# Graph attention on one core: masks packed as 16-bit halves, four shared PSUM banks instead of two, TensorE's visits in pairs and the tasks between them dealt anew

## The chip, the core and the metric

One core of a Trainium2 chip runs the program. The metric is the device time of one execution in microseconds; the median of several executions is compared. The core has TensorE (PE, matmuls and transposes, writes PSUM), VectorE (DVE), ScalarE (ACT), GpSimd (POOL) and SyncE (SP, which issues most of the DMAs here). PSUM has eight banks of 512 fp32 columns.

## What is computed

Sixteen graphs of 512 nodes with 384 features go through four layers: three of graph attention (GAT, 12 heads of 32) and, as the second, one of masked multi-head attention. Each layer is x = x + layer(relu(layernorm(x)), adj). The change touches the GAT layers:

```python
h = einsum('bnd,ade->bane', feat_in, W); th = tanh(h)
attn_src, attn_dst = einsum(th, w_src), einsum(th, w_dst)
attn = attn_src + swapaxes(attn_dst, 2, 3)
attn = where(attn >= 0, attn, 0.2 * attn)
attn = where(~adj[:, None], -999.0, attn)
attn = softmax(attn, axis=-1)
feat_out = elu(einsum('banm,bame->bane', attn, h) + b)
gate = sigmoid(feat_in @ H_w.T + H_b)
return gate * feat_out + (1.0 - gate) * feat_in
```

The exponential of a sum is written as a product, so a head's softmax weights are (up to factors per node) max(v, u) times the 0/1 mask.

## The kernel before, in words

Every engine runs a program of its own, tied to the others by semaphores. `walk` runs GAT (layer 0), the MHA layer, and then GAT twice (layers 2 and 3) as one section. `gat_periods` lays out a GAT section: `pre`, then one period a graph, then `drain`. In the period of graph i, TensorE does the attention of graph i, the projections of graph i+1, turns back the result of graph i-1 and transposes the normalized input of graph i+2.

- **Visits** v0 to v5 (`attend`): visit v = 2g + half covers a group g of four heads and half of the source nodes, two tiles t. It is 16 matmuls, four at a time side by side in column tiles of 32: the sums `acc` (bank 4) and the denominators `den` (bank 5). It needs the weights `wts[:, v % 2]`.
- **weights(i, s, v)** on VectorE (L1031) makes these with eight instructions: max(vb, ucol) * mask, where the mask lies in PSUM, one bank of fp32 for each tile t. wts has two halves, so the weights of v wait until visit v-2 is done.
- **Tasks** on TensorE (`task`, one bank each): T0 to T2 transpose hn, H0 to H3 multiply by W, HT0 to HT2 transpose h, D multiplies tanh(h) by w_src and w_dst (three column tiles), C turns these to columns, Z0 to Z3 multiply by H_w. ScalarE empties each bank (`empty`): to hnT, hb, thT, `rows` and `vrow`, ucol and dcol, zb. H0 needs T2's result, HT0 those of H, D that of HT2, C that of D.
- **Turning back** (`turn_back`): den and bk0 to bk2 transpose denT and accT of graph i-1, emptied to dens and o1.
- **RING** is the list that sets the order of tasks and gives each its bank. The banks are `ring[pos % 2]`, 6 and 7, and `free_bank` makes a task wait until ScalarE has emptied the one before it in the same bank. Banks 0 to 3 hold the mask.
- `convert_mask` (ScalarE, L768) copies two tiles of the mask, uint8 in SBUF, to two banks as fp32 for half a graph, once the last weights that read them are made. `load_mask` brings the bytes by DMA.
- The rest of a period: on VectorE `stats` (layernorm of graph i+2), `invert_dens` (needs dens), `finish` (ELU and gate of graph i-1, L1043 and L1047, needs `exps` from ScalarE), `dmax` (maximum over D's bank, ahead of the exponentials of `rows` and `vrow`). `vrow` goes to DRAM and comes back in `vb`, spread over the partitions. On GpSimd `scale_o` (two operations on o1 of graph i-1), `rsqrt` (i+2), `result` (i-1), `skip_product` and `skip_sum` (i; L1252, L1257), `add_h`, `values`, `bias_z` (i+1). On ScalarE `normalize` (hn of graph i+2, L709) waits for `skip_sum` of graph i, as both use hn[:, s], and `open_gate` for `bias_z`.
- SP, in a period: `late_v` (the third part of vb), the next mask, `v_to_dram`, `early_v`, the result's store and `load_x`. New weights for the third GAT layer are loaded between two periods, and TensorE waits for them with `new_layer`.

Of the kernel before, what the change touches and what calls it, by code (L numbers as in the profile page):

```python
# [6 lines left out]
F32R = mybir.dt.float32r  # L7
U8 = mybir.dt.uint8
ALU = mybir.AluOpType
# [11 lines left out]
Q = 4  # L21
# [13 lines left out]
RING = (("den", 0), ("H", 0), ("bk", 0), ("bk", 1), ("bk", 2), ("H", 1), ("H", 2), ("H", 3), ("HT", 0), ("HT", 1),  # L35
        ("HT", 2), ("D", 0), ("Z", 0), ("C", 0), ("Z", 1), ("Z", 2), ("Z", 3), ("T", 0), ("T", 1), ("T", 2))
NR = len(RING)

TASK = {key: n for n, key in enumerate(RING[17:] + tuple(k for k in RING[:17] if k[0] not in ("den", "bk")))}
# [24 lines left out]
def program(nc, x, adj, adj_t, gat_w, gat_wsd, gat_bias, wq, wk, wv, wf, mha_bias, mha_bf, out):  # L64
    ctx = ExitStack()
    with ctx:
# [38 lines left out]
        maskb = sb("maskb", [P, 2, NT, N], U8)  # L105
# [35 lines left out]
        mask, acc, den, ring = banks[0:4], banks[4], banks[5], banks[6:8]  # L141
# [106 lines left out]
        def gat_periods(eng, first, layers, pre, period, drain, new_layer, new_hbias):  # L248
# [3 lines left out]
            for layer in range(layers):  # L252
                base = first + layer * B
                period(base + 1, 1, True, 2)
                with eng.Fori(0, B // 2 - 2) as j:
                    for s in range(2):
                        period(base + 2 + j * 2 + s, s, True, 2)
                if layer < layers - 1:
                    period(base + B - 2, 0, True, 2)
                    new_layer(base + B, layer + 1)  # L260
                    period(base + B - 1, 1, True, 2)
                    period(base + B, 0, True, 2)
                    new_hbias(base + B + 1, layer + 1)
# [5 lines left out]
        def bank_of(pos):  # L269
            return ring[pos % 2]  # L270
# [19 lines left out]
        def _(sp):  # L290
            sp.sem_inc(stored, 1)

            def load_mask(s, src):
                sp.dma_start(maskb[:, s], src.rearrange("(t p) n -> p t n", p=P)).then_inc(mask_in[s], 16)

            def gat(first, layers, off):
# [45 lines left out]
                def period(i, s, prev, nxt, k2, k3):  # L342

                    late_v(i, s)
                    if k2 is not None:
                        sp.wait_ge(mask_ready, 2 * i + 2)
                        met(sp)
                        load_mask(s, adj_t[k2])
# [10 lines left out]
                load_mask(0, adj_t[0])  # L359
                load_mask(1, adj_t[1])  # L360
# [6 lines left out]
                for layer in range(layers):  # L367
# [7 lines left out]
                    if layer < layers - 1:  # L375
                        sp.wait_ge(stored, (base + off + 8) * 16 + 1)
                        period(base + 13, 1, 12, True, 15, 0)
                        period(base + 14, 0, 13, True, 0, 1)
                        sp.wait_ge(task_free, (base + B) * NTASK)
                        weights_in(2)  # L380
# [51 lines left out]
        def _(pe):  # L432
# [3 lines left out]

            def free_bank(i, pos, prev):

                p = pos - 2
                while p >= 0 and not prev and RING[p] in BACK:  # L440
                    p -= 2
                if p < 0:
                    p += NR
                    if not (isinstance(i, int) and i < 0):
                        pe.wait_ge(task_free, (i + 1) * NTASK + TASK[RING[p]] + 1)
                    else:
                        pe.wait_ge(task_free, TASK[RING[p]] + 1)
                elif RING[p] in BACK:
                    pe.wait_ge(back_free, (i - 1) * NBACK + BACK[RING[p]] + 1)
                else:  # L450
                    g = i + 2 if RING[p][0] == "T" else i + 1
                    pe.wait_ge(task_free, g * NTASK + TASK[RING[p]] + 1)

            def task(i, s, key, prev, first=False):
# [4 lines left out]
                g = i + 2 if kind == "T" else i + 1  # L459
                if not first or n == 2:  # L460
# [6 lines left out]
                elif kind in "HZ":  # L467
                    cols = slice(0, D) if kind == "H" else slice(D, 2 * D)
                    if key == ("H", 0):
                        pe.wait_ge(task_free, g * NTASK + TASK["T", 2] + 1)  # L470
# [3 lines left out]
                elif kind == "HT":  # L474
                    for t in range(NT):
                        if t == NT - 1 and n == 0:
                            pe.wait_ge(task_free, g * NTASK + TASK["H", 3] + 1)
# [32 lines left out]
            def turn_back(i, s, key, prev=True, drained=False):  # L510
# [4 lines left out]
                if drained:  # L515
                    if pos >= 2 and pos != 3:
                        pe.wait_ge(back_free, (i - 1) * NBACK + BACK[RING[pos - 2]] + 1)
# [12 lines left out]
            def gat(first, layers, off):  # L530
                def pre(i):
                    if i:
                        pe.wait_ge(m_task_free, B * MT)
                        pe.wait_ge(m_out_read, B * NT + 1)
                    for n in range(KC):
                        task(i - 2, 0, ("T", n), False, True)
                    for key in RING[:17]:
                        if key == ("H", 0):
                            pe.wait_ge(w_in, 32 * (2 if first else 1))
                        if key not in BACK:  # L540
                            task(i - 1, 1, key, False)
                    for n in range(KC):
                        task(i - 1, 1, ("T", n), False)

                def period(i, s, prev, nxt):
                    def tasks(*keys):
                        for key in keys:
# [3 lines left out]
                            elif nxt == 2 or nxt and key[0] != "T":  # L551
# [22 lines left out]
                def new_layer(i, layer):  # L574
                    pe.wait_ge(w_in, 96)

                gat_periods(pe, first, layers, pre, period, drain, new_layer, lambda i, layer: None)
# [118 lines left out]
        def _(act):  # L696
# [15 lines left out]
            def empty(i, s, key):  # L712
# [3 lines left out]
                g = i + 2 if kind == "T" else i + 1  # L716
# [45 lines left out]
            def convert_mask(i, s, half_of, seen):  # L762
# [4 lines left out]
                for t in (2 * half_of, 2 * half_of + 1):  # L767
                    last = nc.scalar.activation(mask[t][:, :], maskb[:, s, t, :], ACT.Copy)  # L768
# [626 lines left out]
```

## Time and profile before

| | us |
|---|---|
| median of 3 runs | 3441.64 (3441.02 to 3446.97) |
| the profiled execution | 3441.07 |
| its span, first to last instruction | 3439.3 |
| PE busy | 3237.9 (94%) |
| DVE busy | 2631.8 (77%) |
| ACT busy | 1773.6 (52%) |
| POOL busy | 1686.9 (49%) |

Busy is the time in which an engine works on an instruction. The ends of matmuls are modelled, and matmuls overlap, so the distance between starts says more than a duration. The first GAT section takes up about the first 785 us, the MHA layer the time to about 1905, the second GAT section with 32 graphs the rest. In a section, v0 of one graph and v0 of the next are the bounds of a period.

### The profile page before, as it was taken

Reading aid. Unit: us, or ns where it says so; the run is one execution under the profiler, and the core shown is the slowest. Engines: PE = TensorE matmul, PEld = TensorE weight load, DVE = VectorE, ACT = ScalarE, POOL = GpSimd, SP = SyncE. Lnnn points to the kernel's source line nnn. Section 1 sums busy time; section 2 is a strip of 40 time slices with the busy share of each in tenths; the row PEclk is TensorE's granted clock in tenths of the full one; section 3 lists DMA queues with packets and bytes.
Section 4 is the critical chain, followed back from the end, with each engine's and each line's share of the span. In section 5 each row is a group of like instructions: output and inputs, shape, how many; then the busy total and the mean of one; then the engine's idle time right before and its main releaser. Section 6 shows DMA issues by size and latency. Waiting matters only on the chain.

```text
span 3439.3 us, 56766 instructions
## 1 busy us (share of the span) xinstructions
PE 3237.9 (94%) x18528; PEld 1535.6 (45%) x18528; DVE 2631.8 (77%) x5099; ACT 1773.6 (52%) x3249; POOL 1686.9 (49%) x924
## 2 busy tenths in 40 slices
PE   6999999986999999999999799999999999999996
PEld 3444444433555555555555344444443444444442
DVE  4888888874667667766666388888888888888886
ACT  3445445434666666656665344454454445545542
POOL 3556556652333333333333245656555565655565
PEclk9999999998999999999999899999999999999998
DMA  2233333212000100110010323332233333223331
GB/s 106 95 117 116 116 116 116 99 61 85 32 32 33 60 31 31 40 53 31 31 49 19 102 108 117 116 115 89 97 107 134 120 117 114 89 96 109 117 105 65
DMA packets 136247, 291.31 MB, mean 85 GB/s; under 512 B 7008, under 2 KB 115936, under 8 KB 117664
## 3 DMA queue, kind: packets, MB, share of 16 engines
q1 hardware_dynamic: 130096, 280.11, 23.6%
q10 hardware_dynamic: 6000, 9.54, 0.8%
q8 instruction: 52, 0.85, 0.1%
q14 instruction: 99, 0.81, 0.1%
HBM read 238.11 MB, written 51.51 MB: 84 GB/s over the span
## 4 chain that ended last, share of the span: by engine, by line
PE 69%; ACT 3%; issue 2%; DVE 1%; DMA 0%; POOL 0%; POOLq 0%; DVEq 0%; SPq 0%; ACTq 0%
PE bank L472 16%; PE bank L502 10%; PE bank L505 10%; PE bank L604 7%; PE bank L637 5%; PE bank L616 5%; PE bank L625 4%; PE bank L647 4%; PE bank L597 4%; PE bank L527 2%; PE bank L466 1%; PE bank L478 1%; ACT hb L723 1%; ACT zb L727 1%; PE bank L482 1%
## 5 line engine op out<-in xcount | busy, mean ns | idle before, releaser
L1031 DVE SCALAR_TENSOR_TENSOR wts<-vb,ucol,bank 128x512 f32<-128x512 f32 x2304 | 1532.5, 738 | 107.4 <-PE bank L505 84.9
L472 PE MATMUL bank<-wcat,hnT 128*128 128x384 f32 x2304 | 820.0, 500 | 10.0 <-ACT hnT L719 1.6
L502 PE MATMUL bank<-wts,negm 128*32 128x512 f32 x4608 | 681.9, 604 | 28.5 <-DVE wts L1031 20.1
L505 PE MATMUL bank<-wts,negm 128*3 128x512 f32 x4608 | 672.8, 596 | 0.0
L472 PEld LDWEIGHTS bank<-wcat,hnT 128*128 128x128 f32 x2304 | 417.1, 191 | 418.5 <-issue 128.9
L1321 POOL TENSOR_SCALAR hn<-ex,rinv 128x512 f32<-128x512 f32 x384 | 265.3, 692 | 666.2 <-DVE rinv L1133 408.0
L1141 DVE COPY wts<-bank 128x512 f32<-128x512 f32 x384 | 260.3, 678 | 171.9 <-PE bank L625 171.5
L913 ACT ACTIVATE ex<-o,nmax 128x512 f32<-128x512 f32 x384 | 275.8, 718 | 154.0 <-DVE nmax L1125 135.1
L1239 POOL TENSOR_TENSOR gate<-zb,zbias 128x1536 f32<-128x1536 f32 x48 | 167.8, 3496 | 353.3 <-ACT zb L727 353.3
L1125 DVE CUSTOM_DVE_ANT_0 o<-bank,negm 128x512 f32<-128x512 f32 x384 | 263.5, 686 | 62.1 <-PE bank L616 43.0
L505 PEld LDWEIGHTS bank<-wts,negm 128*3 128x3 f32 x4608 | 132.5, 86 | 364.5 <-issue 364.5
L616 PE MATMUL bank<-k_parts,q_parts 128*128 128x512 f32 x768 | 274.8, 439 | 15.2 <-DVE nmax L1125 12.2
L1245 POOL TENSOR_TENSOR o<-o,rcp 128x1536 f32<-128x1536 f32 x48 | 133.4, 2780 | 313.6 <-ACT o L759 313.6
L502 PEld LDWEIGHTS bank<-wts,negm 128*32 128x32 f32 x4608 | 137.7, 110 | 319.5 <-issue 286.4
L1262 POOL TENSOR_TENSOR res<-ex,skip 128x1536 f32<-128x1536 f32 x48 | 166.3, 3464 | 212.6 <-DVE ex L1047 212.6
L604 PE MATMUL bank<-hnT,wcat 128*128 128x512 f32 x576 | 262.9, 592 | 1.2 <-ACT hnT L883 1.2
L727 ACT ACTIVATE zb<-bank 128x384 f32<-128x384 f32 x192 | 94.2, 491 | 299.0 <-PE bank L472 299.0
L625 PEld LDWEIGHTS bank<-ident,hn 128*128 128x128 f32 x1536 | 189.8, 141 | 110.1 <-issue 76.4
L625 PE MATMUL bank<-ident,hn 128*128 128x128 f32 x1536 | 231.1, 273 | 3.9 <-DVE wts L1141 1.9
L723 ACT ACTIVATE hb<-bank 128x384 f32<-128x384 f32 x192 | 93.3, 486 | 217.5 <-PE bank L472 217.5
L1011 DVE TENSOR_REDUCE dm<-bank 96x1 f32<-96x512 f32 x48 | 33.0, 688 | 221.1 <-PE bank L482 221.1
L637 PE MATMUL bank<-wts,skip 128*64 128x512 f32 x768 | 175.4, 598 | 0.8 <-DVE wts L1141 0.8
(97 smaller groups left out, 4411.9 us busy)
## 6 DMA issues: line engine op xcount, KB each, us to landing
vb<-vd SPq DMA_DIRECT2D x144, 1024.0 KB, 8.2
out<-res SPq DMA_DIRECT2D x64, 768.0 KB, 9.6
xin<-out SPq DMA_DIRECT2D x44, 768.0 KB, 7.9
maskb<-adj_t SPq DMA_DIRECT2D x48, 256.0 KB, 6.0
res<-out SPq DMA_DIRECT2D x16, 768.0 KB, 4.7
xin<-x SPq DMA_DIRECT2D x14, 768.0 KB, 7.9
maskb<-adj SPq DMA_DIRECT2D x16, 256.0 KB, 6.4
xin<-out ACTq DMA_DIRECT2D x4, 768.0 KB, 6.3
```

The lines of the kernel that those rows point to most:

```text
L472: last = nc.tensor.matmul(bank[:, 0:D], hnT[:, c, n * P:(n + 1) * P], wcat[:, c, cols], start=c == 0, stop=c == KC - 1)
L502: nc.tensor.matmul(acc[32 * q:32 * q + 32, :], vals[:, s, t, Q * g + q, :], wts[:, v % 2, tt, q, :], start=t == 0, stop=t == NT - 1, tile_ ...
L505: last = nc.tensor.matmul(den[32 * q:32 * q + GROUPS, :], dden[:, s, t, Q * g + q, 2 - g:5 - g], wts[:, v % 2, tt, q, :], start=g == 0 and ...
L604: last = nc.tensor.matmul(bank[:, :], w[:, k, c * P:(c + 1) * P], hnT[:, k, :], start=k == 0, stop=k == KC - 1)
L616: last = nc.tensor.matmul(s_ps[u % 2][:, :], q_parts[:, h, t * P:(t + 1) * P], k_parts[:, part, h, :], start=part == 0, stop=part == 1)
L625: last = nc.tensor.transpose(pt_ps[u % 2][:, k * P:(k + 1) * P], probs[:, u % 3, k * P:(k + 1) * P], ident[:, :])
L637: last = nc.tensor.matmul(ctx_ps[64 * a:64 * a + 64, :], mv_tile[:, s, k, h * MD:(h + 1) * MD], probT[:, (s + q) % 2, a, k, :], start=k == ...
L913: nc.scalar.activation(expd[:, r, :], scores[:, r, :], ACT.Exp, bias=nmax[:, r:r + 1], scale=-1.0, accum_out=rsum[:, r:r + 1]).then_inc(m_ ...
L1031: last = nc.vector.scalar_tensor_tensor(out=wts[:, v % 2, tt, q, :], in0=vb[:, Q * g + q, :], scalar=ucol[:, s, t, Q * g + q:Q * g + q + 1 ...
L1125: nc.vector.tensor_tensor_reduce(out=scores[:, r, :], in0=s_ps[u % 2][:, :], in1=negm[:, s, u % NT, :], scale=-1.0, scalar=3e38, op0=ALU.a ...
L1141: nc.vector.tensor_copy(probT[:, (s + q) % 2, h % 2, :, t * P:(t + 1) * P], pt_ps[u % 2].rearrange("p (k n) -> p k n", k=NT)).then_inc(m_p ...
L1321: nc.gpsimd.tensor_scalar(probs[:, r, :], expd[:, r, :], rinv[:, r:r + 1], 1.0, ALU.mult, ALU.mult).then_inc(m_prob_ready, 1)
```

## The change

1. The mask. On the host, the transposed adjacency is laid out as four bytes for each pair of tiles: byte 0 is tile 2*half, byte 2 is tile 2*half+1. ScalarE copies these as int32 to one bank for each half, and VectorE reads a tile as the low or high 16 bits of every word. The mask so takes two banks (0 and 1), and each mask DMA is 512 KB instead of 256 KB.
2. The ring has four banks (2, 3, 6, 7), and `free_bank` looks four positions back.
3. On TensorE v0 and v1 stand together, and v4 and v5. Between them: H2, den, bk0 to bk2, H3, HT0 to HT2; v2, D, v3; Z0, C, Z1 to Z3, T0 to T2; v4, v5; H0, H1. T0 to T2, H0 and H1 (AHEAD) belong to graph i+2.
4. The other engines' order follows. VectorE: stats behind w3, finish behind w5. ScalarE: normalize ahead of Z1, conversions of the mask between Z1 and T0, one copy each. GpSimd: result behind skip_sum and values, add_h last.
5. The weights for the third GAT layer are requested once Z3 has been emptied, in the period before, and awaited only by H0.

```diff
-RING = (("den", 0), ("H", 0), ("bk", 0), ("bk", 1), ("bk", 2), ("H", 1), ("H", 2), ("H", 3), ("HT", 0), ("HT", 1),
+AHEAD = (("T", 0), ("T", 1), ("T", 2), ("H", 0), ("H", 1))
+RING = (("H", 2), ("den", 0), ("bk", 0), ("bk", 1), ("bk", 2), ("H", 3), ("HT", 0), ("HT", 1), ("HT", 2), ("D", 0),
...
-        maskb = sb("maskb", [P, 2, NT, N], U8)
+        maskb = sb("maskb", [P, 2, 2, N, 4], U8)
...
-        mask, acc, den, ring = banks[0:4], banks[4], banks[5], banks[6:8]
+        mask, acc, den, ring = banks[0:2], banks[4], banks[5], (banks[2], banks[3], banks[6], banks[7])
+        mask_words = [m.bitcast(I32) for m in mask]
+        mask_of = [m.bitcast(U16).rearrange("p (n k) -> p k n", k=2) for m in mask]
...
-            return ring[pos % 2]
+            return ring[pos % len(ring)]
...
+                    if next_layer is not None:
+                        sp.wait_ge(task_free, (i + 1) * NTASK + TASK["Z", 3] + 1)
+                        weights_in(next_layer)
...
                     if key == ("H", 0):
+                        pe.wait_ge(w_in, 32 * weights_of[0])
                         pe.wait_ge(task_free, g * NTASK + TASK["T", 2] + 1)
...
                     attend(i, s, 0)
+                    attend(i, s, 1)
                     if not nxt:
                         pe.wait_ge(task_free, (i + 1) * NTASK)
-                    tasks(*RING[0:5])
-                    attend(i, s, 1)
-                    tasks(*RING[5:11])
+                    tasks(*RING[0:9])
                     attend(i, s, 2)
-                    tasks(*RING[11:12])
+                    tasks(("D", 0))
                     attend(i, s, 3)
-                    tasks(*RING[12:15])
+                    tasks(*RING[10:18])
                     attend(i, s, 4)
-                    tasks(*RING[15:16])
                     attend(i, s, 5)
-                    tasks(*RING[16:20])
+                    tasks(*RING[18:20])
...
-                for t in (2 * half_of, 2 * half_of + 1):
-                    last = nc.scalar.activation(mask[t][:, :], maskb[:, s, t, :], ACT.Copy)
-                last.then_inc(mask_ready, 1)
+                nc.scalar.activation(mask_words[half_of], maskb[:, s, half_of, :, :].rearrange("p n b -> p (n b)").bitcast(I32),
+                                     ACT.Copy).then_inc(mask_ready, 1)
...
-                                                              scalar=ucol[:, s, t, Q * g + q:Q * g + q + 1], in1=mask[t][:, :],
+                                                              scalar=ucol[:, s, t, Q * g + q:Q * g + q + 1], in1=mask_of[half_of][:, tt, :],
...
+                    weights(i, s, 2)
+                    if prev:
+                        invert_dens(i - 1)
+                    weights(i, s, 3)
                     if nxt == 2:
                         stats(i + 2, s)
-                    if prev:
-                        invert_dens(i - 1)
-                    weights(i, s, 2)
-                    weights(i, s, 3)
-                    if prev:
-                        finish(i - 1, 1 - s)
                     if nxt:
                         dmax(i, s)
                     weights(i, s, 4)
                     weights(i, s, 5)
+                    if prev:
+                        finish(i - 1, 1 - s)
...
-                    if prev:
-                        result(i - 1, 1 - s, off)
                     skip_product(i, s)
                     skip_sum(i, s)
                     if nxt:
+                        values(i + 1, 1 - s)
+                    if prev:
+                        result(i - 1, 1 - s, off)
+                    if nxt:
+                        bias_z(i + 1, 1 - s)
                         add_h(i + 1, 1 - s)
-                        values(i + 1, 1 - s)
-                        bias_z(i + 1, 1 - s)
```

On TensorE, from behind v3 in a period (L472 is an H or Z task, L487 is C, L502 and L505 are the visits' two kinds, L466 a T), before:

```order
L472 MATMUL bank6<-wcat,hnT 128x384 x3
L487 MATMUL bank7<-ident,rows 128x128 x4
L472 MATMUL bank6<-wcat,hnT 128x384 x3
L502 MATMUL bank4<-wts,negm 32x512 x4
L505 MATMUL bank5<-wts,negm 3x512 x4
L502 MATMUL bank4<-wts,negm 32x512 x4
L505 MATMUL bank5<-wts,negm 3x512 x4
L472 MATMUL bank7<-wcat,hnT 128x384 x3
```

The same place after the change (lines are L490, L505, L483, L520 and L523 now):

```order
L490 MATMUL bank6<-wcat,hnT 128x384 x3
L505 MATMUL bank7<-ident,rows 128x128 x4
L490 MATMUL bank2<-wcat,hnT 128x384 x3
L490 MATMUL bank3<-wcat,hnT 128x384 x3
L490 MATMUL bank6<-wcat,hnT 128x384 x3
L483 MATMUL bank7<-ident,hn 128x128 x4
L483 MATMUL bank2<-ident,hn 128x128 x4
L483 MATMUL bank3<-ident,hn 128x128 x4
L520 MATMUL bank4<-wts,negm 32x512 x4
L523 MATMUL bank5<-wts,negm 3x512 x4
```

Z2, Z3 and the three T moved ahead of v4, and no two tasks that follow each other share a bank.

On VectorE, from the reciprocal in a period to the end of its w5 (L1031 x16 is two visits' weights, L1043 and L1047 are finish, L1011 to L1016 dmax), before:

```order
L1039 RECIPROCAL rcp<-dens 128x48
L1031 SCALAR_TENSOR_TENSOR wts<-vb,ucol,bank 128x512 x16
L1043 SCALAR_TENSOR_TENSOR ex<-ex,o 128x1536
L1047 SCALAR_TENSOR_TENSOR ex<-ex,gate 128x1536
L1011 TENSOR_REDUCE dm<-bank 96x1
L1014 STREAM_SHUFFLE dm<-dm 96x1
L1016 TENSOR_SCALAR dm<-dm,nslope 96x1
L1031 SCALAR_TENSOR_TENSOR wts<-vb,ucol,bank 128x512 x16
```

The same place after the change (weights are L1043, finish L1055 and L1059):

```order
L1051 RECIPROCAL rcp<-dens 128x48
L1043 SCALAR_TENSOR_TENSOR wts<-vb,ucol,bank 128x512 x8
L1009 BN_STATS st<-xin 128x6 x4
L1014 BN_AGGR mv<-st 128x2 x4
L1017 TENSOR_SCALAR veps<-mv 128x4
L1066 TENSOR_SCALAR nmean<-mv 128x4
L1023 TENSOR_REDUCE dm<-bank 96x1
L1026 STREAM_SHUFFLE dm<-dm 96x1
L1028 TENSOR_SCALAR dm<-dm,nslope 96x1
L1043 SCALAR_TENSOR_TENSOR wts<-vb,ucol,bank 128x512 x16
L1055 SCALAR_TENSOR_TENSOR ex<-ex,o 128x1536
L1059 SCALAR_TENSOR_TENSOR ex<-ex,gate 128x1536
```

finish moved from ahead of dmax to behind w5, stats from behind w1 to behind w3, and the reciprocal from ahead of w2 to ahead of w3.

On ScalarE, from the emptying of Z0 in a period (L727 zb, L740 the three of C, L768 the mask, L709 normalize), before:

```order
L727 ACTIVATE zb<-bank6 128x384
L740 ACTIVATE ucol<-bank7 128x48
L740 ACTIVATE dcol<-bank7 128x48
L740 ACTIVATE negm<-bank7 128x48
L727 ACTIVATE zb<-bank6 128x384
L768 ACTIVATE bank0<-maskb 128x512
L768 ACTIVATE bank1<-maskb 128x512
L709 ACTIVATE hn<-xin,nmr,rstd 128x384 x4
L727 ACTIVATE zb<-bank7 128x384
L768 ACTIVATE bank2<-maskb 128x512
L768 ACTIVATE bank3<-maskb 128x512
```

The same place after the change (L740 zb, L753 C, L780 the mask, L722 normalize):

```order
L740 ACTIVATE zb<-bank6 128x384
L753 ACTIVATE ucol<-bank7 128x48
L753 ACTIVATE dcol<-bank7 128x48
L753 ACTIVATE negm<-bank7 128x48
L722 ACTIVATE hn<-xin,nmr,rstd 128x384 x4
L740 ACTIVATE zb<-bank2 128x384
L780 ACTIVATE bank0<-maskb 128x512
L740 ACTIVATE zb<-bank3 128x384
L740 ACTIVATE zb<-bank6 128x384
L780 ACTIVATE bank1<-maskb 128x512
```

normalize moved ahead of Z1's emptying, and two copies of the mask are left of four.

## Rows read from the trace of the kernel before

**Rows 1.** The page's busy time, share of the span and instructions of each engine

```profile
PE 3237.9 (94%) x18528; PEld 1535.6 (45%) x18528; DVE 2631.8 (77%) x5099; ACT 1773.6 (52%) x3249; POOL 1686.9 (49%) x924
```

**Rows 2.** Mean busy time of two whole periods (v0 to v0), with TensorE's granted clock

```profile
555.07:600.81 45.74, 44.80 (x291) 18.97 (x290) 39.19 (x66) 22.81 (x40) 27.46 (x11) 1.00 0.31 109
sum 91.48, PE 89.52 PEld 37.98 DVE 78.18 ACT 45.37 POOL 54.70; mean PE 44.76 PEld 18.99 DVE 39.09 ACT 22.68 POOL 27.35
```

**Rows 3.** TensorE's timeline: start us, us, instructions, idle before; about one period

```profile
520.85 6.07 PE L472 MATMUL bank<-wcat,hnT 128*128 128x384 f32 x18
526.76 0.49 PE L478 MATMUL bank<-ident,hb 128*128 128x128 f32 x3
527.51 0.76 PE L478 MATMUL bank<-ident,hb 128*128 128x128 f32 x5 [0.25 <-ACT hb L723]
528.52 0.66 PE L478 MATMUL bank<-ident,hb 128*128 128x128 f32 x4 [0.25 <-ACT thT L729]
529.11 1.07 PE L502 MATMUL bank<-wts,negm 128*32 128x512 f32 x8
...
536.96 2.20 PE L472 MATMUL bank<-wcat,hnT 128*128 128x384 f32 x6
539.00 0.60 PE L487 MATMUL bank<-ident,rows 128*128 128x128 f32 x4
539.75 2.20 PE L472 MATMUL bank<-wcat,hnT 128*128 128x384 f32 x6
541.88 1.07 PE L502 MATMUL bank<-wts,negm 128*32 128x512 f32 x8
...
553.19 1.95 PE L466 MATMUL bank<-ident,hn 128*128 128x128 f32 x12
555.07 1.07 PE L502 MATMUL bank<-wts,negm 128*32 128x512 f32 x8
555.95 1.04 PE L505 MATMUL bank<-wts,negm 128*3 128x512 f32 x8
556.81 1.04 PE L502 MATMUL bank<-wts,negm 128*32 128x512 f32 x8
...
558.64 0.66 PE L527 MATMUL bank<-ident,denT 128*128 128x128 f32 x4
559.13 2.10 PE L472 MATMUL bank<-wcat,hnT 128*128 128x384 f32 x6
```

**Rows 4.** Timeline of all engines in a period: start us, us, instructions, idle before

```profile
501.65 1.07 PE L502 MATMUL bank<-wts,negm 128*32 128x512 f32 x8
...
505.43 5.36 DVE L1031 SCALAR_TENSOR_TENSOR wts<-vb,ucol,bank 128x512 f32<-128x512 f32 x8 [0.42 <-PE bank L505]
...
518.06 2.78 POOL L1245 TENSOR_TENSOR o<-o,rcp 128x1536 f32<-128x1536 f32 x1 [6.54 <-ACT o L759]
...
524.33 1.02 POOL L1218 TENSOR_TENSOR rstd<-veps,mhalf 128x4 f32<-128x4 f32 x1
...
534.85 16.10 DVE L1031 SCALAR_TENSOR_TENSOR wts<-vb,ucol,bank 128x512 f32<-128x512 f32 x24
...
543.41 2.49 ACT L709 ACTIVATE hn<-xin,nmr,rstd 128x384 f32<-128x384 f32 x4
```

**Rows 5.** Groups by line: count | busy us, mean ns of one | idle before

```profile
L1031 DVE SCALAR_TENSOR_TENSOR wts<-vb,ucol,bank 128x512 f32<-128x512 f32 x2304 | 1532.5, 738 | 107.4 <-PE bank L505 84.9 <-ACT zb L727 9.1 <-DMA vb<-vd 8.7
L1257 POOL TENSOR_TENSOR skip<-skip,hn 128x1536 f32<-128x1536 f32 x48 | 165.9, 3457 | 3.8
L768 ACT ACTIVATE bank<-maskb 128x512 f32<-128x512 uint8 x192 | 106.6, 594 | 0.0
L1043 DVE SCALAR_TENSOR_TENSOR ex<-ex,o 128x1536 f32<-128x1536 f32 x48 | 84.0, 1750 | 20.4 <-ACT ex L788 20.4
```

**Rows 6.** TensorE's timeline at a section's first v0, and at the new layer's

```profile
51.73 1.49 PE L502 MATMUL bank<-wts,negm 128*32 128x512 f32 x8 [3.72 <-DVE wts L1031]
...
2647.82 1.94 PE L502 MATMUL bank<-wts,negm 128*32 128x512 f32 x8 [4.41 <-DMA wsd<-gat_wsd]
```

More of the change, by code:

```diff
@@ L246, in walk, with gat_periods @@
             gat(B, 2, B)
-        def gat_periods(eng, first, layers, pre, period, drain, new_layer, new_hbias):
+        def gat_periods(eng, first, layers, pre, period, drain, new_weights=None, new_zbias=None, new_hbias=None):
             pre(first)
@@ L258, in gat_periods @@
                 if layer < layers - 1:
+                    if new_weights is not None:
+                        new_weights()
                     period(base + B - 2, 0, True, 2)
-                    new_layer(base + B, layer + 1)
+                    if new_zbias is not None:
+                        new_zbias()
                     period(base + B - 1, 1, True, 2)
                     period(base + B, 0, True, 2)
-                    new_hbias(base + B + 1, layer + 1)
+                    if new_hbias is not None:
+                        new_hbias()
             end = first + layers * B
@@ L435, in _ @@
             pe.sem_inc(m_out_done, 1)
+            weights_of = [0]
             def free_bank(i, pos, prev):
-                p = pos - 2
+                p = pos - len(ring)
                 while p >= 0 and not prev and RING[p] in BACK:
-                    p -= 2
+                    p -= len(ring)
+                if p >= 0 and RING[p] in BACK:
+                    pe.wait_ge(back_free, (i - 1) * NBACK + BACK[RING[p]] + 1)
+                    return
+                of = i + 1
                 if p < 0:
                     p += NR
[L444 to L451, printed above, removed]
+                    of = i
+                g = of + 1 if RING[p] in AHEAD else of
+                if not (isinstance(g, int) and g < 0):
                     pe.wait_ge(task_free, g * NTASK + TASK[RING[p]] + 1)
@@ L458, in task @@
                 bank = bank_of(pos)
-                g = i + 2 if kind == "T" else i + 1
-                if not first or n == 2:
+                g = i + 2 if key in AHEAD else i + 1
+                if not first:
                     free_bank(i, pos, prev)
@@ L515, in turn_back @@
                 if drained:
-                    if pos >= 2 and pos != 3:
-                        pe.wait_ge(back_free, (i - 1) * NBACK + BACK[RING[pos - 2]] + 1)
+                    if pos >= len(ring) and RING[pos - len(ring)] in BACK:
+                        pe.wait_ge(back_free, (i - 1) * NBACK + BACK[RING[pos - len(ring)]] + 1)
                 else:
@@ L534, in pre @@
                         pe.wait_ge(m_out_read, B * NT + 1)
[L535 to L539, printed above, removed]
+                    for key in AHEAD:
+                        task(i - 2, 0, key, False, key in AHEAD[:KC])
+                    for key in RING:
                         if key not in BACK:
                             task(i - 1, 1, key, False)
-                    for n in range(KC):
-                        task(i - 1, 1, ("T", n), False)
                 def period(i, s, prev, nxt):
@@ L572, in drain, with new_weights @@
                         turn_back(i + 1, 1 - s, key, True, True)
-                def new_layer(i, layer):
-                    pe.wait_ge(w_in, 96)
-                gat_periods(pe, first, layers, pre, period, drain, new_layer, lambda i, layer: None)
+                def new_weights():
+                    weights_of[0] += 1
+                gat_periods(pe, first, layers, pre, period, drain, new_weights=new_weights)
             def mha(before):
@@ L811, in pre @@
                     convert_mask(i, 0, 1, None)
-                    for n in range(KC):
-                        empty(i - 2, 0, ("T", n))
-                    for key in RING[:17]:
+                    for key in AHEAD:
+                        empty(i - 2, 0, key)
+                    for key in RING:
                         if key == ("D", 0):
@@ L820, in pre @@
                             empty(i - 1, 1, key)
-                    for n in range(KC):
-                        empty(i - 1, 1, ("T", n))
                 def period(i, s, prev, nxt):
@@ L856, in drain @@
                     exps(i)
-                gat_periods(act, first, layers, pre, period, drain, lambda i, layer: None, lambda i, layer: None)
+                gat_periods(act, first, layers, pre, period, drain)
             def mha(before):
@@ L1079, in drain @@
                     finish(i, s)
-                gat_periods(dve, first, layers, pre, period, drain, lambda i, layer: None, lambda i, layer: None)
+                gat_periods(dve, first, layers, pre, period, drain)
             def mha(before):
@@ L1300, in drain @@
                     result(i, s, off)
-                gat_periods(pool, first, layers, pre, period, drain,
-                            lambda i, layer: pool.wait_ge(zbias_in, 48), lambda i, layer: bias_of_h(2))
+                gat_periods(pool, first, layers, pre, period, drain, new_zbias=lambda: pool.wait_ge(zbias_in, 48),
+                            new_hbias=lambda: bias_of_h(2))
             def mha(before):
```

58 lines of the change are left out of this document (33 added, 25 removed).

## The prediction

> **What bounds the kernel now.** I read the busy times first, then the mean of two periods, then TensorE's instructions in order of time, last those of the engines that it waits for. TensorE is busy 94% of the span, VectorE 77%, ScalarE 52%, GpSimd 49% [rows 1]. In the GAT layers one period (one graph) is 45.74 us, with TensorE busy 44.8, VectorE 39.1, ScalarE 22.7, GpSimd 27.4 and a granted clock of 1.00 [rows 2]. So TensorE's own sequence is the period, and the question is what stands in it besides the work. Three things do [rows 3]:
> - A visit (the four-way column-tiled matmuls of attend) that is followed by other work takes 3.57 us (555.07 to 558.64). Inside a visit two groups of four start every 0.86 (555.95 to 556.81), so the eight groups are 3.42 and the exit costs 0.15. D, also column-tiled, is two groups, 0.86; v2, D and v3 without a break take 7.85 (529.11 to 536.96), which is 6.99 for two visits and one exit.
> - Entering a visit: an H or Z task inside a run takes 1.97 (18 matmuls from 520.85 to 526.76), ahead of a visit 2.13 (539.75 to 541.88), so 0.16 for the entry. Twelve transposes take 1.88 ahead of a visit (553.19 to 555.07); a block of four takes 0.49 where a matmul follows (558.64 to 559.13), so 1.47 and an entry of 0.41.
> - Waits for a bank or for a result: 0.25 until hb lies in SBUF (real data), 0.25 until ScalarE has emptied thT's bank, and Z1 begins 0.75 after C for a block of 0.49, 0.26 too long. The last two come from a ring of two banks.
>
> **The period, piece by piece.** Before there are five runs of column-tiled work (v0; v1; v2 D v3; v4; v5), after it three (v0 v1; v2 D v3; v4 v5). The new period by the same rows:
> - v0 v1: 6.99.
> - H2, den, bk0 to bk2, H3, HT0 to HT2: two H at 1.97, seven blocks of four transposes at 0.49, the 0.25 for H3's hb, entry 0.41: 8.03. Before, the last HT also waited 0.25 for its bank; with four banks that bank was emptied two tasks ago, and the wait goes. What is late next there is only H3's copy, counted.
> - v2 D v3: 7.85, unchanged.
> - Z0, C, Z1 to Z3, T0 to T2: four at 1.97, four blocks at 0.49, entry 0.41: 10.25; the 0.26 behind C goes.
> - v4 v5: 6.99. H0 H1: 3.94 and entry 0.16: 4.10.
> The sum is 44.2 against 45.74: 1.53 less. Of this 0.51 is the two bank waits, 0.87 two exits (0.30), one entry from transposes (0.41) and one from a matmul (0.16), and the rest small turns beside C and den.
>
> **Does VectorE keep up?** Its wts buffer has two halves, so weights of visit v wait for visit v-2. A set of eight instructions that waited for a visit starts 3.78 after that visit began (501.65 to 505.43); eight take 5.3, and from the row of 24 (16.10) sixteen take 10.65 [rows 4]. With v4's start as time 0: w0 runs 3.78 to 9.1, w1 to 14.4. TensorE wants w0 at 6.99+4.10=11.09 and w1 at 14.51. The margin of w1 is about zero; I charge 0.1 us a period. The other tie is slack: D starts at 529.11+3.42=532.53, and behind its maximum the weights go on 2.3 later (534.85) [rows 3, 4]. So w4 and w5 end 12.9 after D's start, and finish adds 3.5 [rows 5] to 16.4, while v4 starts at 0.86+3.57+10.25=14.7 and w0 may start only 3.78 later, at 18.5: 2 us to spare. w2, the reciprocal and w3 end some 3.5 ahead of v3's need. VectorE's work stays 39 of 44.3.
>
> **The mask as 16-bit halves.** Each group of eight weights reads the mask from PSUM; that instruction is 738 ns by itself and 0.67 apart in a row [rows 4, 5]. No row shows VectorE with a 16-bit input at a step of two. ScalarE reads uint8 at 594 ns for 512 elements (L768) [rows 5], no slower than VectorE its 512 fp32, so a conversion on read costs nothing to see there; that is the nearest row and I take no change. Bounds: nothing gained below (the other two operands stay fp32 and VectorE is not the limit), and one extra cycle an element, 0.53 more, at the top. On ScalarE one copy takes the place of two, 48x2x0.59=57 us less busy, worth nothing, since the copies end ahead of w0 either way. The mask's DMA doubles to 512 KB; its use comes more than half a period after its issue, so only the first loads, in front of x, could count (0 to 2 us; I take 1).
>
> **GpSimd and ScalarE, the new order.** T0 needs hn, and normalize waits for skip_sum, which now stands ahead of result. From bk2's end: ScalarE's copies 2.1, scale_o 6.27 (518.06 to 524.33), rsqrt and its follower 1.4, product and sum 3.46 each, normalize 2.5 [rows 4, 5]: about 19.4 us with the hand-overs. TensorE goes from bk2's end to T0 in 20.3 (H3 1.97, HT with its wait 1.72, entry 0.41, 7.85, then Z0, C, Z1 to Z3 8.37). So it is hidden by about 1 us, where before hn was ready at 545.9 for a T0 at 553.19, 7 us early. Values still comes ahead of H0's emptying, by 10 us. result waits for finish, ends at about 5.6 behind v4, bias_z at 9.1, add_h at 12.6; scale_o begins at about 23.7. SP issues the late vb and the mask behind load_x, near 13, for use at 32 and later. v's way through DRAM has some 3 us more room than before.
>
> **Ends and seams.** (a) First period of each of the two sections: v0 waits 3.72 for w0 [rows 6]. H0 and H1 of the next graph (3.9) move into that hole, and the ring of four takes away about 1.2 in pre: 5 each, 10 in all, less 1 for the masks. (b) New weights between the second and third GAT layer: v0 waits 4.41 for wsd and then its eight matmuls take 1.94 instead of 1.07, at the lower clock [rows 6]; the visit costs about 2.6 more. The load is now awaited only at H0, and v4 and v5 (6.99) stand between Z3 and H0, so both go: 7 us, bounds 4 and 7. (c) Last period of a section: VectorE is the bound there and its chain is equally long; I take 1 each for a wait for the reciprocal, bounds 0 and 1.5.
>
> **Sum.** The first section has 14 whole periods between its first and its last D, the second 30. 44x(1.53-0.1)=63; with 9, 7 and 2: 81 us. Against the profiled execution, 3441.07 (span 3439.3), which lies 0.6 under the median: 3360. The MHA layer in the middle is untouched.
>
> **Rivals.**
> 1. A new wait once a period. The chain through scale_o, skip_sum and normalize is hidden by 1 us, w1 by nothing. If one of them comes 0.3 to 1.0 late, 13 to 44 us of the gain go: 3373 to 3404. For it: three engines hand over in a row. Against: all durations are of steady rows.
> 2. The change doesn't do what it says: the 0.15, 0.16 and 0.41 at the edges are modelled ends, or are paid inside the pair. Then only the bank waits go, 44x0.51=22, with seams 18: 3401.
> 3. Slower: the mask's reading. v4, w0, w1, v1 is a closed chain, so each nanosecond more on a weights instruction costs 16 a period. From about 0.1 us an instruction (15%) the 1.53 is used up. With 0.53 more, VectorE alone needs 48x1.2+7.5=65 us a period, and the kernel takes about 4350.
> 4. Slower by the clock. The granted clock is 1.00 in these periods [rows 2] and fell only after a wait of 4 us [rows 6]; if it fell once a period for one visit, 2.6x44=114 us: 3474. The trace gives no ground, since TensorE's waits get fewer. The Trainium skill (TensorE: Matmul & The Clock Gate, A second HAM failure mode) says that cycling through PSUM banks in each iteration made the clock go up and down; the ring now cycles through four. By that rule this rival would hold; rows of this kernel cycle through two banks at full clock.
>
> **How the numbers follow.** My case 0.62 (3348 to 3372, by the bounds of the seams and w1's margin), rival 1 0.19, rival 2 0.06, rival 3 0.05, rival 4 0.02; 0.03 for a gain beyond 95 us, 0.03 for one eaten up whole. A measurement of this kernel can tell about 0.2%, 7 us. Faster 0.90, same 0.03, slower 0.07. The range leaves out the slow rivals and the far tail: 3343 to 3404.
>
> **What would show it.** Right: the period in steady state at 44.2 to 44.4; two visits back to back 6.99; no wait ahead of Z1 or the last HT, one of 0.25 in HT0; L1031's successor at 738 ns; no wait for gat_wsd; v0 of a section following H1 within 1 us. Wrong: T0 with a wait for ScalarE's hn (rival 1), v1 or v0 with a wait for VectorE's wts beyond 0.1 (rivals 1, 3), visits' exits as large as before in sum (rival 2), a granted clock under 1.00 in the periods (rival 4).

## The result: 3302.7 us, and the profile after

The changed kernel takes 3302.73 us (median of 4, 3298.59 to 3303.52) against 3443.5 for the one before: a ratio of 0.9586, 95% interval 0.9572 to 0.9600. That is 141 us less where 81 were forecast, and it lies below the stated range (3343 to 3404). The direction was right. The size was wrong, above all what the longer ring gives. The profiled execution spans 3300.5 us (3439.3 before).

The page after: busy times, the granted clock in 40 slices, and the weights' group with TensorE's H and Z tasks.

```profile
PE 3142.5 (95%) x18528; PEld 1550.7 (47%) x18528; DVE 2646.3 (80%) x5099; ACT 1696.4 (51%) x3153; POOL 1688.8 (51%) x924
...
PEclk9999999998999999999999999999999999999998
...
L1043 DVE SCALAR_TENSOR_TENSOR wts<-vb,ucol,bank 128x512 f32<-128x512 f32 x2304 | 1528.0, 738 | 109.3 <-PE bank L523 91.3
L490 PE MATMUL bank<-wcat,hnT 128*128 128x384 f32 x2304 | 798.5, 494 | 3.3 <-ACT hnT L732 3.3
```

Against [rows 1, 5]: the count of matmuls is the same, their modelled busy time is 95 us less, ScalarE's is 77 less, and a weights instruction that reads the mask as 16-bit halves takes 738 ns, to the nanosecond what it took with fp32.

One whole period after, v4 to v4 (columns as in [rows 2]):

```profile
516.20:559.42 43.22, 42.97 (x292) 19.34 (x291) 39.54 (x66) 21.14 (x38) 27.44 (x10) 1.00 0.32 122
```

TensorE's timeline of that period after. L520 and L523 are the visits, L490 H and Z, L545 den and bk, L496 HT, L500 D, L505 C, L483 T.

```profile
516.20 1.06 PE L520 MATMUL bank<-wts,negm 128*32 128x512 f32 x8
...
523.20 4.14 PE L490 MATMUL bank<-wcat,hnT 128*128 128x384 f32 x12
527.27 1.07 PE L520 MATMUL bank<-wts,negm 128*32 128x512 f32 x8
...
534.27 2.20 PE L490 MATMUL bank<-wcat,hnT 128*128 128x384 f32 x6
536.32 0.60 PE L545 MATMUL bank<-ident,denT 128*128 128x128 f32 x4
536.75 1.47 PE L545 MATMUL bank<-ident,accT 128*128 128x128 f32 x12
538.06 2.10 PE L490 MATMUL bank<-wcat,hnT 128*128 128x384 f32 x6
540.00 0.49 PE L496 MATMUL bank<-ident,hb 128*128 128x128 f32 x3
540.74 1.20 PE L496 MATMUL bank<-ident,hb 128*128 128x128 f32 x9 [0.25 <-ACT hb L736]
541.88 1.06 PE L520 MATMUL bank<-wts,negm 128*32 128x512 f32 x8
...
549.73 2.20 PE L490 MATMUL bank<-wcat,hnT 128*128 128x384 f32 x6
551.77 0.60 PE L505 MATMUL bank<-ident,rows 128*128 128x128 f32 x4
552.21 5.97 PE L490 MATMUL bank<-wcat,hnT 128*128 128x384 f32 x18
558.01 1.47 PE L483 MATMUL bank<-ident,hn 128*128 128x128 f32 x12
559.42 1.06 PE L520 MATMUL bank<-wts,negm 128*32 128x512 f32 x8
```

Laid beside [rows 3]:

| piece of the period | before | forecast | after |
|---|---|---|---|
| v0 and v1, v4 and v5 | 4 x 3.57 | 2 x 6.99 | 7.00 (516.20 to 523.20), 7.00 (527.27 to 534.27) |
| v2 D v3 | 7.85 | 7.85 | 7.85 |
| eight H and Z tasks | 16.2 | 15.9 | 15.9 |
| T0 to T2, ahead of a visit | 1.88 | 1.88 | 1.41 |
| HT0 to HT2, ahead of a visit | 2.35 | 2.13 | 1.88 |
| bk0 to bk2 | 1.95 (ahead of a visit) | 1.47 | 1.31 (ahead of H3) |
| C; den | 0.75; 0.49 | 0.49; 0.49 | 0.44; 0.43 |
| sum | 45.7 | 44.2 | 43.22 |

The visits, the matmul tasks and D came out as forecast. What the sum missed, 0.98, lies in the blocks of transposes: 0.47 at T, 0.25 at HT, 0.16 at bk and 0.11 at C and den. The 44 transposes took 7.4 us a period before and 5.5 after.

The start times of dmax, 48 in each trace, divide the gain. The mean period falls from 45.80 to 43.22, 2.58 less, and 44 of those are 113.7 us (forecast 63). The first period of each section gives 4.0 and 4.9, what lies before the first dmax 0.5, the stretch from the first section's last dmax to the second's first 5.3, the new weights 7.0 and the end 3.4: 25.1 us (forecast 18). Together this is 138.8, the difference of the spans.

### The profile page after: what moved, and what is told of

It reads as the page before. It is cut to its first block, busy times and chain, and to the rows that moved or that the text cites. A ratio compares the mean times of both kernels' runs of the same rounds, so it can differ in the third digit from the quotient of the medians.

```text
span 3300.5 us, 56674 instructions
## 1 busy us (share of the span) xinstructions
PE 3142.5 (95%) x18528; PEld 1550.7 (47%) x18528; DVE 2646.3 (80%) x5099; ACT 1696.4 (51%) x3153; POOL 1688.8 (51%) x924
## 4 chain that ended last, share of the span: by engine, by line
PE 70%; DVE 2%; issue 2%; ACT 1%; DMA 0%; POOL 0%; POOLq 0%; DVEq 0%; SPq 0%; ACTq 0%
PE bank L490 15%; PE bank L520 10%; PE bank L523 10%; PE bank L617 7%; PE bank L650 5%; PE bank L629 5%; PE bank L638 4%; PE bank L660 4%; PE bank L610 4%; PE bank L545 2%; PE bank L483 1%; DVE wts L1043 1%; PE bank L496 1%; PE bank L500 1%; ACT hb L736 0%
## 5 line engine op out<-in xcount | busy, mean ns | idle before, releaser
L1043 DVE SCALAR_TENSOR_TENSOR wts<-vb,ucol,bank 128x512 f32<-128x512 f32 x2304 | 1528.0, 738 | 109.3 <-PE bank L523 91.3
L490 PE MATMUL bank<-wcat,hnT 128*128 128x384 f32 x2304 | 798.5, 494 | 3.3 <-ACT hnT L732 3.3
L520 PE MATMUL bank<-wts,negm 128*32 128x512 f32 x4608 | 672.8, 596 | 20.9 <-DVE wts L1043 20.9
L523 PE MATMUL bank<-wts,negm 128*3 128x512 f32 x4608 | 668.1, 592 | 0.0
L490 PEld LDWEIGHTS bank<-wcat,hnT 128*128 128x128 f32 x2304 | 420.0, 190 | 367.9 <-issue 82.6
L520 PEld LDWEIGHTS bank<-wts,negm 128*32 128x32 f32 x4608 | 144.9, 109 | 334.6 <-issue 273.1
L523 PEld LDWEIGHTS bank<-wts,negm 128*3 128x3 f32 x4608 | 131.5, 86 | 358.9 <-issue 358.9
L786 ACT ACTIVATE accT<-bank 128x512 f32<-128x512 f32 x144 | 86.0, 597 | 303.1 <-PE bank L523 289.6
L1260 POOL TENSOR_TENSOR o<-o,hbias 128x1536 f32<-128x1536 f32 x48 | 167.0, 3479 | 3.8
```

The lines of the kernel that those rows point to most:

```text
L490: last = nc.tensor.matmul(bank[:, 0:D], hnT[:, c, n * P:(n + 1) * P], wcat[:, c, cols], start=c == 0, stop=c == KC - 1)
L520: nc.tensor.matmul(acc[32 * q:32 * q + 32, :], vals[:, s, t, Q * g + q, :], wts[:, v % 2, tt, q, :], start=t == 0, stop=t == NT - 1, tile_ ...
L523: last = nc.tensor.matmul(den[32 * q:32 * q + GROUPS, :], dden[:, s, t, Q * g + q, 2 - g:5 - g], wts[:, v % 2, tt, q, :], start=g == 0 and ...
L1043: last = nc.vector.scalar_tensor_tensor(out=wts[:, v % 2, tt, q, :], in0=vb[:, Q * g + q, :], scalar=ucol[:, s, t, Q * g + q:Q * g + q + 1 ...
```

## Experiments

The theories. **W**: with two banks TensorE waited for emptied banks inside rows that look like work, and four banks take these waits away. **P**: the gain beyond the forecast comes from the new order, for instance because transposes ahead of a visit are dear in themselves, as the prediction's entry of 0.41 has it.

### The ring of four in the old order

```diff
-        mask, acc, den, ring = banks[0:4], banks[4], banks[5], banks[6:8]
+        mask, acc, den, ring = banks[0:2], banks[4], banks[5], (banks[2], banks[3], banks[6], banks[7])
...
-                        if t == NT - 1 and n == 0:
-                            pe.wait_ge(task_free, g * NTASK + TASK["H", 3] + 1)
+                        if t % 3 == 0 and n == 0:
+                            pe.wait_ge(task_free, g * NTASK + TASK["H", 3 if t else 2] + 1)
```

The packed masks and free_bank are taken from the change; every engine keeps the order of before. So this run has the longer ring and the packed masks together.

> The kernel before with the packed masks and the ring of four banks alone; every engine keeps its old order. Theory W: the two-bank ring hid waits inside the rows of transposes (12 of them took 1.88 us before and 1.41 after), 1.95 us a period in all with the two waits that the timeline named. So the period falls from 45.83 (mean of two) to about 43.9, and the time to some 3350 (3340 to 3362). Rival P: only the 0.5 to 0.7 us of named waits are the ring's, and the rest of the unforeseen gain came from the new order (transposes that stand ahead of a visit are dear in themselves): period 45.2, time about 3413.

Measured: 3352.5 us, ratio 0.9733 (0.9717 to 0.9749); every steady period is 43.84. TensorE's timeline of this kernel: Z3, T and the start of v0, further on bk and the start of v1 (L480 H and Z, L474 T, L510 visits, L535 den and bk):

```profile
530.89 2.20 PE L480 MATMUL bank<-wcat,hnT 128*128 128x384 f32 x6
532.93 1.47 PE L474 MATMUL bank<-ident,hn 128*128 128x128 f32 x12
534.34 1.06 PE L510 MATMUL bank<-wts,negm 128*32 128x512 f32 x8
...
540.34 1.47 PE L535 MATMUL bank<-ident,accT 128*128 128x128 f32 x12
541.74 1.06 PE L510 MATMUL bank<-wts,negm 128*32 128x512 f32 x8
```

Twelve transposes ahead of a visit take 1.41 and 1.40 here, in the very place and order where they took 1.88 and 1.95 before. So the entry from transposes was never 0.41: after the change twelve take 1.31 ahead of a matmul and 1.41 ahead of a visit, which leaves 0.10. P falls. The ring gives 1.96 us a period here.

The trace of before had shown it, in rows that the prediction did not read. Its weight-load rows (PEld) at the same T tasks:

```profile
553.19 0.36 PEld L466 LDWEIGHTS bank<-ident,hn 128*128 128x128 f32 x3 [0.18 <-issue]
553.93 0.96 PEld L466 LDWEIGHTS bank<-ident,hn 128*128 128x128 f32 x8 [0.38 <-ACT zb L727]
```

T1 needs the bank of Z3, and its weight load waits 0.38 for ScalarE's copy to zb. The row of matmuls for the same twelve, 553.19 with x12 and 1.95 us [rows 3], names no wait. For bk a matmul row of that period does name one, which the prediction's list of waits leaves out (before):

```profile
515.34 0.60 PE L527 MATMUL bank<-ident,accT 128*128 128x128 f32 x4
516.16 1.20 PE L527 MATMUL bank<-ident,accT 128*128 128x128 f32 x8 [0.22 <-ACT hb L723]
```

The packed masks also spare ScalarE two copies a period. No run has them with two banks in the old order, but the trace of before shows that the mask's copies did not delay the ones that TensorE waited for. ScalarE made the copy for T1 after it had itself sat idle for Z3 (before):

```profile
553.39 0.49 ACT L727 ACTIVATE zb<-bank 128x384 f32<-128x384 f32 x1 [1.02 <-PE bank L472]
```

It was idle in the same way for 1.68 us ahead of H0's copy, which bk1 needs, for 0.42 ahead of HT0's, which HT2 needs, and for 1.50 ahead of Z0's, which Z1 needs.

### The new order with two banks

```diff
-        mask, acc, den, ring = banks[0:2], banks[4], banks[5], (banks[2], banks[3], banks[6], banks[7])
+        mask, acc, den, ring = banks[0:2], banks[4], banks[5], (banks[6], banks[7])
```

In addition, T2 waits for T0's bank in the very first tasks.

> The changed kernel with the ring cut to two banks (6 and 7); packed masks and all of the new order stay. Theory W: the order alone is worth 0.58 us a period (two exits and entries) and the ring waits come back, with a new one: Z3 needs the bank that Z1 leaves, and Z1 is emptied behind normalize, at least 1 us late. Period 45.8 to 47.5, time 3430 to 3510. Rival P: the order carries the gain, period about 44, time about 3350.

Measured: 3451.7 us, ratio 1.0017 (1.0007 to 1.0027), periods of 46.5. TensorE's timeline of this kernel:

```profile
524.85 1.09 PE L545 MATMUL bank<-ident,accT 128*128 128x128 f32 x8 [0.23 <-ACT hb L736]
526.75 0.65 PE L545 MATMUL bank<-ident,accT 128*128 128x128 f32 x4 [0.81 <-ACT o L772]
...
549.85 0.66 PE L483 MATMUL bank<-ident,hn 128*128 128x128 f32 x4 [0.35 <-ACT hnT L732]
```

W's size was right and its place was not: Z2 and Z3 run without a gap, while bk2 waits 0.81 for bk0's copy, which ScalarE makes behind copy_acc. By distance of starts, den and bk take 1.5 us more than in the changed kernel, T 0.9, HT 0.5, and C and the Z tasks 0.4 together, which is the 3.3 between the two periods. By itself the new order with two banks is worth nothing: it even loses 0.7 a period against the kernel before.

### Three banks

```diff
-        mask, acc, den, ring = banks[0:2], banks[4], banks[5], (banks[2], banks[3], banks[6], banks[7])
+        mask, acc, den, ring = banks[0:2], banks[4], banks[5], (banks[2], banks[3], banks[6])
...
-                p = pos - len(ring)
-                while p >= 0 and not prev and RING[p] in BACK:
-                    p -= len(ring)
+                p = pos - 1
+                while p % NR % len(ring) != pos % len(ring) or not prev and RING[p % NR] in BACK:
+                    p -= 1
...
```

> The changed kernel with three shared banks (2, 3, 6) in its ring. Theory W (a task waits until ScalarE has emptied the bank one ring length before): in the trace of the changed kernel ScalarE empties bk0 at about 538.5 while H3, which would take that bank, starts at 538.06, so 0.4 to 0.5 of waiting there, and T0 to T2 follow the emptying of Z1 to Z3 (behind normalize) by 0.2 to 0.6, just enough. Each wait costs about 0.2 more than it shows. Period 43.7 to 44.2, time 3325 to 3350. Rival: three banks are as good as four: 3303.

Measured: 3328.08 us, ratio 0.9660 (0.9644 to 0.9676), periods of 43.78. TensorE's timeline of this kernel:

```profile
543.96 2.20 PE L490 MATMUL bank<-wcat,hnT 128*128 128x384 f32 x6 [0.30 <-ACT o L772]
546.00 0.49 PE L496 MATMUL bank<-ident,hb 128*128 128x128 f32 x3
```

The wait is where it was expected, at H3 behind bk0's copy. It shows 0.30, and the period is 0.56 longer. In this order the three-bank ring already gives 2.7 of the 3.3 us between two banks and four.

### Visits apart again

```diff
                     attend(i, s, 0)
-                    attend(i, s, 1)
                     if not nxt:
                         pe.wait_ge(task_free, (i + 1) * NTASK)
-                    tasks(*RING[0:9])
+                    tasks(*RING[0:2])
+                    attend(i, s, 1)
+                    tasks(*RING[2:9])
...
                     attend(i, s, 4)
+                    tasks(*RING[18:19])
                     attend(i, s, 5)
-                    tasks(*RING[18:20])
+                    tasks(*RING[19:20])
```

> The changed kernel with the visits taken apart again on TensorE alone: H2 and den stand between v0 and v1, H0 between v4 and v5. Theory W: two more exits (0.15) and entries (0.14) a period, 0.58 times 48 is 28 us: 3331, period 43.80. Rival P: an entry costs up to 0.41 and the pairs carry more, 1.1 us a period or above: 3355 or more. If edges cost nothing: 3303.

Measured: 3330.29 us, ratio 0.9666 (0.9650 to 0.9682), periods of 43.84. Two breaks cost 0.62 a period, so an exit and an entry together cost 0.31. TensorE's timeline of this kernel, v4, H0, v5:

```profile
520.14 1.07 PE L520 MATMUL bank<-wts,negm 128*32 128x512 f32 x8
...
523.71 2.20 PE L490 MATMUL bank<-wcat,hnT 128*128 128x384 f32 x6
525.84 1.06 PE L520 MATMUL bank<-wts,negm 128*32 128x512 f32 x8
```

A visit with its exit is 3.57, and H0, with a visit on either side, takes 2.13, the same numbers as before the change. Also, this kernel and the ring of four in the old order have the same period, 43.84, though all other engines run in different orders: beyond ring and pairs the new order gives nothing to the steady period. Whether the pairs need the other engines' new order is not shown, since no run has the pairs with their old one. The next two runs show how little room these engines leave.

### The GpSimd chain 2 us longer

```diff
                 at_least(pool, hn_ready, i)
+                for n in range(2):
+                    nc.gpsimd.tensor_tensor(spare[:, n, :], veps[:, :], mhalf[:, :], ALU.pow)
```

> The changed kernel with two more power operations of 1.02 us each on GpSimd ahead of rstd in every period (their results are not used). This is the price of the first rival of the prediction. In the trace of the changed kernel hn is ready 1.0 us ahead of T0 and ScalarE waits for skip_sum before it, so 2.04 more makes T0 wait 1.0 and with the restart 1.3: period 44.3 to 44.5, time 3350 to 3365. If the chain had more room than that: 3303.

Measured: 3369.97 us, ratio 0.9776 (0.9759 to 0.9793), periods of 44.60. TensorE's timeline of this kernel, T0 and T1, then T2:

```profile
530.87 1.09 PE L484 MATMUL bank<-ident,hn 128*128 128x128 f32 x8 [0.81 <-ACT hn L723]
532.14 0.66 PE L484 MATMUL bank<-ident,hn 128*128 128x128 f32 x4 [0.18 <-ACT zb L741]
```

T0 now waits for hn, and T2 for Z2's copy, which on ScalarE stands behind normalize, Z1's copy and one copy of the mask. The period is 1.38 longer, the time 5 us above what was expected, since the second wait had not been counted. The mechanism of the prediction's first rival is real: the chain through hn sets the period as soon as it is more than about 1 us longer. In the changed kernel hn is ready just ahead of T0 (ScalarE's timeline, after):

```profile
511.29 2.51 ACT L722 ACTIVATE hn<-xin,nmr,rstd 128x384 f32<-128x384 f32 x4 [1.63 <-POOL skip L1269]
```

It ends at 513.80 for a T0 at 514.80; ScalarE sits idle 1.63 for skip_sum ahead of it.

### One more weights instruction

```diff
+                if v == 1:
+                    last = nc.vector.scalar_tensor_tensor(out=spare[:, :], in0=vb[:, 3, :], scalar=ucol[:, s, 3, 3:4],
+                                                          in1=mask_of[1][:, 1, :], op0=ALU.max, op1=ALU.mult)
                 last.then_inc(wts_ready, 1)
```

> The changed kernel with one more weights instruction (0.67 us, its result not used) at the end of w1 in every period. v1 starts 0.2 behind w1's end now, of which 0.1 is the hand-over, so v1 will wait 0.5 to 0.6, and 0.2 more with the restart: period 43.8 to 44.0, time 3328 to 3342. If VectorE had room: 3303. Also read: what one instruction with the 16-bit mask costs.

Measured: 3333.79 us, ratio 0.9673 (0.9657 to 0.9690), periods of 43.76. The added instruction's own view and v1 on TensorE's timeline, in this kernel:

```profile
L1048 DVE SCALAR_TENSOR_TENSOR spare<-vb,ucol,bank x48: 737/742/747, 54.0 to 3283.6; 128x512 f32<-128x512 f32 x48
```

```profile
536.09 1.06 PE L521 MATMUL bank<-wts,negm 128*32 128x512 f32 x8 [0.33 <-DVE spare L1048]
```

0.67 us more on VectorE, the step of these instructions in a row, makes the period 0.54 longer, so w1 had 0.13 to spare. The chain v4, w0, w1, v1 is all but closed, as the prediction had worked out; in the changed kernel it just fits:

```profile
519.91 10.62 DVE L1043 SCALAR_TENSOR_TENSOR wts<-vb,ucol,bank 128x512 f32<-128x512 f32 x16 [1.44 <-PE bank L523]
```

It starts 3.71 behind v4's start (516.20) and its sixteen end at 530.53, for a v1 that starts at 530.73.

### The last wait taken away

```diff
                 elif kind == "HT":
-                    for t in range(NT):
-                        if t % 3 == 0 and n == 0:
-                            pe.wait_ge(task_free, g * NTASK + TASK["H", 3 if t else 2] + 1)
-                        last = nc.tensor.transpose(bank[:, t * P:(t + 1) * P], hb[:, t, n * P:(n + 1) * P], ident[:, :])
+                    if n == 0:
+                        pe.wait_ge(task_free, g * NTASK + TASK["H", 2] + 1)
+                    for t in range(NT - 1):
+                        nc.tensor.transpose(bank[:, t * P:(t + 1) * P], hb[:, t, n * P:(n + 1) * P], ident[:, :])
+                    if n < KC - 1:
+                        return
+                    pe.wait_ge(task_free, g * NTASK + TASK["H", 3] + 1)
+                    t = NT - 1
+                    for n in range(KC):
+                        to = bank_of(RING.index(("HT", n)))
+                        last = nc.tensor.transpose(to[:, t * P:(t + 1) * P], hb[:, t, n * P:(n + 1) * P], ident[:, :])
+                        if n < KC - 1:
+                            last.then_inc(task_done, 1)
```

> The changed kernel with the twelve HT transposes in another order: the nine of node tiles 0 to 2 into three banks first, then the three that need H3. Theory: the wait of 0.25 us for hb, the last one in the period, is covered by six more transposes (0.64 us), so the period falls from 43.22 to 42.97 and the time by 12 us to 3291. Rival: what follows (D waits for HT2's result, T0 for hn with 1.0 us to spare, v1 for w1 with 0.1) is late next and takes it back: 3303.

Measured: 3281.03 us (3277.53 to 3283.85), ratio 0.9524 (0.9508 to 0.9540), periods of 42.75. It beats both kernels: 22 us under the changed one, where 12 were expected. TensorE's timeline of this kernel, H3, the nine and the three transposes, v2:

```profile
530.77 2.10 PE L490 MATMUL bank<-wcat,hnT 128*128 128x384 f32 x6
532.70 1.15 PE L496 MATMUL bank<-ident,hb 128*128 128x128 f32 x9
533.69 0.49 PE L503 MATMUL bank<-ident,hb 128*128 128x128 f32 x3
534.11 1.06 PE L529 MATMUL bank<-wts,negm 128*32 128x512 f32 x8
```

HT takes 1.41 instead of 1.88. The wait had shown 0.25 and cost 0.47.

## Why the prediction was wrong in size

1. **That TensorE's own sequence is the period, and that two visits back to back take 6.99**: right, 7.00. The pairs are worth 0.62 a period (visits apart), where the forecast counted 0.87, with 0.41 of it for an entry from transposes (next item). Its 0.16 for an entry from a matmul was read at Z1, which also stood behind a wait for a bank: Z1 takes 2.13 there and 2.03 with the ring of four in the old order.
2. **"Twelve transposes take 1.88 ahead of a visit ... so 1.47 and an entry of 0.41"**: this is the step that failed. The 1.88 held a wait of 0.47 for a bank. It was taken for the cost of the work and of the switch, and so carried over into the new period at T and HT; the 0.49 of den, which stood behind a visit, was too much for bk as well. The ring of four in the old order showed 1.41 in place of 1.88. The forecast credited the ring with the two bank waits, 0.51 us a period; it gives 1.96, three quarters of the 2.58 of the whole change. This term was mis-sized, and the bank waits at T and bk were not in it at all.
3. **"0.25 until ScalarE has emptied thT's bank"**: the place was right and the cost too small. A wait shown as 0.25 costs 0.47, the 0.30 of three banks costs 0.56, the 0.33 of v1 costs 0.54. The matmul rows' ends are modelled and reach over the gap, so the idle column holds only what is left of it. The difference of starts would have told: HT from 526.76 to 529.11 is 2.35 [rows 3] for twelve transposes that need 1.41, which is two waits of 0.47.
4. **VectorE keeps up**: right. w1 has 0.13 to spare, and the 0.1 charged was not paid. VectorE did not become the new bound.
5. **The 16-bit mask costs nothing**: right, 738 ns, and 742 for the added instruction. ScalarE's busy time fell by 77 us. The mask's copies account for 50 of them, where 57 were forecast (106.6 us of busy time before [rows 5], 96 copies of 589 ns after). No run has this alone; ScalarE's idle time ahead of the copies that TensorE waited for (ring of four in the old order) says that it is worth nothing by itself.
6. **hn is hidden by about 1 us**: right, 1.00 in the trace. Rival 1 did not come, but its price was too low. It counted 44 us for a chain 1.0 us late; with 2.04 us more, T0 starts 0.98 late, and this costs 1.38 a period, 67 us in all.
7. **Seams**: 18 forecast, 25 measured. The new weights gave the 7.0 that were forecast, the first periods 4.0 (4.5 with the 0.5 of pre) and 4.9, the end 3.4 where 1 was taken. The stretch across the MHA layer gave 5.3, and its parts (first section's end, second's pre) were not told apart. The sum had no term for the clock at these seams. Behind the wait for w0 the granted clock was 0.73 from 51.7 to 58.0 before (between the levels of 1.2 and 2.4 GHz), and is 1.00 there after (2.4 GHz). In the last period TensorE waited 5.08 for weights before, with a granted clock of 0.56 behind it (3405.6 to 3411.7); after, the longest such wait is 2.15, and the clock stays 1.00 (3245 to 3280).
8. **The clock (rival 4)**: not seen. The granted clock stays 1.00 in the periods with four banks in turn. The Trainium skill (TensorE: Matmul & The Clock Gate, A second HAM failure mode) tells of a kernel that cycled through PSUM banks, in which short idle times of TensorE between groups of matmuls made the clock go up and down. The traces here do not agree with it for this kernel: with two, three and four banks the steady periods have a granted clock of 1.00, and the longer ring takes idle time away.

The range failed for the same reason as item 2: its lower end had only the bounds of the seams in it, and no bound for waits that lie inside rows that look busy.

## What to carry to other kernels

Where several small tasks on TensorE share a few PSUM banks, take the least time that a block ever needs per instruction (0.11 us for one of these transposes) and compare every block with it by the distance of starts. What is over, beyond the 0.1 or so of an edge to a visit, is most likely a wait, whatever the idle column says. Read the weight-load rows too: they can name the engine that is waited for, as at T1. A second step: issue what is independent of the last result for all banks first, and the dependent rest after it, as the last experiment did.

## What was not expected of the hardware

- A wait ahead of a matmul or transpose costs 0.2 to 0.3 us more than the timeline shows: 0.25 cost 0.47, 0.30 cost 0.56, 0.33 cost 0.54.
- Leaving the column-tiled matmuls and entering them again costs 0.31 together. Of this 0.15 is the exit. The entry is 0.10 from transposes (1.41 against 1.31 for twelve) and as much from a matmul: between transposes an H or Z task takes 1.94 (538.06 to 540.00), and Z1 ahead of a visit takes 2.03 with the ring of four in the old order. The rest is a slower start behind a visit: Z0 takes 2.04 there (549.73 to 551.77).
- VectorE reads 16-bit halves at a step of two from PSUM, beside two fp32 operands, at the speed of fp32 (738 ns for 512), and ScalarE copies 512 int32 from SBUF into PSUM as int32 in about 0.6 us, as it did uint8 to fp32.
